# The next batch's norm cut into twelve pieces over three attention steps, and x loaded first in the setup

### Which function is being tuned?

```python
x = x + mamba(layernorm(x))        # 1
x = x + ffn(layernorm(x))          # 2

def mamba(x):                      # _norm(v, axes): minus mean, over sqrt(var + eps)
    h  = _norm(x, (1, 2)) @ w_in.T + b_in          # one mean and variance for the batch element
    h0 = h
    hc = conv1d_3_taps(h) + conv_b
    h  = silu(_norm(hc, (seq,)))
    Bm, Cm = h @ w_B.T + b_B, h @ w_C.T + b_C
    Delta  = softplus((h @ w_d1.T + b_d1) @ w_d2.T + b_d2)
    states = scan over seq of exp(-Delta*A) and Delta*h*Bm, for 16 states
    y = sum over states of states*Cm + D*h
    return _norm(y * silu(h0), (seq,)) @ w_out.T + b_out + x

def ffn(x):
    xn = rmsnorm(x, gamma1)
    q, k, v = 16 heads of 64; rope(q, k); causal softmax attention
    attn_out = ctx @ o_w + o_b + xn
    an = rmsnorm(attn_out, gamma2)
    return shared_expert(an) + top3_of_31_experts(an) + an + attn_out
```

### What does the change do?

In the setup, x of batch 0 is loaded first. The loads that the first chain needs (`early`) have a semaphore of their own, and so have the positions. The barrier behind the setup is gone. VectorE does the norm of x first, then the small tables, the angles and the turns of the sine before the moments of the convolution, and the turns of the cosine behind its norm. ScalarE takes sine and cosine behind the state scan of batch 0 and loads the exponential table again afterwards; the sign goes into the sine as its scale.

In attention of batches 0 to 2, the norm of the next x moves from slots 0, 1, 2, 4 and 6 of step 7 to twelve pieces in steps 4, 5 and 6, each behind the row minima of its slot. GpSimd's inverse roots move with it. In step 7, x0 is turned in slots 0 and 2 instead of 5 and 9, and the input product stands in slots 4 and 6 instead of 10 and 13. Parts of the diff left out here are tile declarations, semaphore names and counts of the barrier at each batch's end.

```diff
@@ -93,7 +93,7 @@
 
 X_PAIR = 10
 X_ALL = X_PAIR * PAIRS + 4
-X0_AT, IN_AT, KEEP_X0_AT = (5, 9), (10, 13), (7, 9)
+X0_AT, IN_AT, KEEP_X0_AT = (0, 2), (4, 6), (1, 3)
 PROLOGUE_X = 6
 PROJ_AT = (0, 2, 4, 6)
 PROLOGUE_BANK = (7, 4, 5, 6)
@@ -102,8 +102,10 @@
 PV_NEW_AT, PV_OLD_AT = (11, 12), (1, 3, 5, 7)
 
 TILE_AT = {14: (4, 5), 15: (6,)}
-NORM_AT = (0, 1, 2, 4, 6)
-SUM_SLOT = 3
+NORM_AT = {(4, 1): ("stats", 0, 3), (4, 3): ("stats", 3, 6), (4, 5): ("stats", 6, 8), (4, 11): ("moments",),
+           (5, 3): ("rows", 0, 3), (5, 5): ("rows", 3, 6), (5, 11): ("rows", 6, 8), (5, 12): ("sums", 0),
+           (5, 13): ("sums", 1), (6, 0): ("partial",), (6, 3): ("global",), (6, 12): ("shift",)}
+ROOT_STEP, SUM_STEP, SUM_SLOT = 4, 6, 2
 HIGH_AT = {4: (0, 0, 0), 5: (0, 0, 1), 6: (0, 1, 0), 7: (0, 1, 1), 9: (1, 0, 0), 10: (1, 0, 1), 11: (1, 1, 0), 13: (1, 1, 1)}
 FIRST_HIGH_AT = {0: (1, 0, 0), 1: (1, 0, 1), 2: (1, 1, 0), 3: (1, 1, 1)}
 LOW_AT = {7: (0, 0), 8: (0, 1), 12: (1, 0), 14: (1, 1)}
@@ -132,14 +134,14 @@
     if kind == "proj":
         return base + k + (2 if first else 0)
     if kind == "old":
-        return base + ((1, 4) if last else (4, 7))[k]
+        return base + 4 + k + (0 if last else (0, 2)[k])
     if kind == "vals":
         return base + k + (6 if first else 5)
     if kind == "x0":
-        return base + 2 * k
+        return base + k
     if kind == "in":
-        return base + (3, 6)[k]
-    return base + ((5, 7) if last else (8, 9))[k]
+        return base + 2 + k
+    return base + (6 if last else 8) + k
 
 
 def program(nc, ins, out):
...
@@ -414,18 +415,17 @@
             return t.rearrange("p i d -> p (i d)")
 
 
-        loads = [(ident[:, :], ins["c_ident"]), (masks32[:, :, :], ins["c_masks"]), (fold32[:, :], ins["c_fold"]),
-                 (resets[:, :], ins["c_resets"].broadcast_to((P, TILES * EXPERTS))),
-                 (w_in[:, :], ins["w_in"]), (w_conv[:, :, :], ins["conv_w"]), (w_bc[:, :], ins["w_bc"]),
-                 (b_bc[:, :], ins["b_bc"].broadcast_to((P, 2 * STATES))), (w_d1[:, :], ins["w_d1"]), (w_d2[:, :], ins["w_d2"]),
+        early = [(cols[:, :], ins["cols"]), (ident[:, :], ins["c_ident"]), (w_in[:, :], ins["w_in"]), (w_conv[:, :, :], ins["conv_w"]),
+                 (masks32[:, :, :], ins["c_masks"]), (fold32[:, :], ins["c_fold"]), (w_bc[:, :], ins["w_bc"]),
+                 (b_bc[:, :], ins["b_bc"].broadcast_to((P, 2 * STATES))), (w_d1[:, :], ins["w_d1"]), (w_d2[:, :], ins["w_d2"])]
+        EARLY_IN = 16 * len(early)
+        loads = [(resets[:, :], ins["c_resets"].broadcast_to((P, TILES * EXPERTS))),
                  (w_out[:, :], ins["w_out"]), (w_router[:, :], ins["router_w"]), (b2_all[:, :], ins["b2"]),
                  (v_w[:, :], ins["v_w"]), (o_w[:, :, :], ins["o_w"]),
                  (router_b[:, :], ins["router_b"].broadcast_to((P, EXPERTS))),
                  (v_b[:, :], ins["v_b"].broadcast_to((P, HEADS * HD)))]
-        loads += [(rows[:, i, :], ins["rows"][i:i + 1, :].broadcast_to((P, P))) for i in range(4)]
+        loads = [(rows[:, i, :], ins["rows"][i:i + 1, :].broadcast_to((P, P))) for i in range(4)] + loads
         ALL_IN = 16 * len(loads)
-
-        first_loads = [(cols[:, :], ins["cols"]), (pos[:, :], ins["c_pos"].broadcast_to((P, SEQ)))]
 
         P_STEPS = 5
 
@@ -435,12 +435,12 @@
                 sp.dma_start(xin[:, :, :], ins["x"][bass.ds(i, 1), :, :].rearrange("o (i p) d -> p (o i) d", p=P)
                              ).then_inc(x_in, 16)
 
-            for dst, src in first_loads:
-                sp.dma_start(dst, src).then_inc(first_in, 16)
             load_x(0)
+            for dst, src in early:
+                sp.dma_start(dst, src).then_inc(early_in, 16)
+            sp.dma_start(pos[:, :], ins["c_pos"].broadcast_to((P, SEQ))).then_inc(pos_in, 16)
             for dst, src in loads:
                 sp.dma_start(dst, src).then_inc(weights_in, 16)
-            part_end(sp, 1)
             for b in range(BATCH):
                 if b + 1 < BATCH:
                     sp.wait_ge(p_step, P_STEPS * b + 1)
...
@@ -513,20 +513,17 @@
         def _(pool):
             for s, c in CREDITS:
                 pool.sem_inc(s, c)
-            pool.memset(nmb[:, :], 0.0)
-            pool.memset(neg_half[:, :], -0.5)
-            pool.memset(mean_of[:, :], 1.0 / P)
-
-            pool.memset(hpad[:, 0:1], 0.0)
+            pool.memset(neg_half[:, :], -0.5).then_inc(p_setup, 1)
+            pool.memset(mean_of[:, :], 1.0 / P).then_inc(p_setup, 1)
+            pool.memset(hpad[:, 0:1], 0.0).then_inc(p_setup, 1)
             pool.memset(hpad[:, SEQ + 1:SEQ + 2], 0.0).then_inc(p_setup, 1)
-            pool.wait_ge(p_setup, 1)
+            pool.wait_ge(p_setup, 4)
             for i in range(2):
                 pool.memset(k_low[i][0][HD:P, :].bitcast(F32), 0.0).then_inc(p_setup, 1)
-            pool.wait_ge(p_setup, 3)
+            pool.wait_ge(p_setup, 6)
             for i in range(2):
                 pool.memset(k_low[i][1][0:HD, :].bitcast(F32), 0.0).then_inc(p_setup, 1)
-            pool.wait_ge(p_setup, 5)
-            part_end(pool, 1)
+            pool.wait_ge(p_setup, 8)
 
             def inverse_root(at, of):
 
@@ -543,6 +540,8 @@
 
                 pool.wait_ge(tok_ready, 2 * b + 1)
                 steps.link(pool.tensor_tensor(both(resid[:, :, :]), both(xin[:, :, :]), both(x0[:, :, :]), ALU.add))
+                if b == 0:
+                    pool.wait_ge(weights_in, ALL_IN)
                 steps.link(pool.tensor_tensor(resid[:, :, :], resid[:, :, :],
                                               b_out_r.unsqueeze(1).broadcast_to((P, TILES, P)), ALU.add))
 
@@ -614,11 +613,9 @@
                                            ALU.subtract).then_inc(low_p, 1)
                         pool.wait_ge(low_p, 2 * m + h + 1 + 4)
 
-                def input_roots():
-                    inverse_root(root_at(b, R_NEXT), slice(0, TILES))
-                    pool.wait_ge(rstd_ready, root_at(b, R_NEXT))
-                    inverse_root(root_at(b, R_NEXT_ALL), slice(0, 1))
-                    pool.wait_ge(rstd_ready, root_at(b, R_NEXT_ALL))
+                def input_root(k, of):
+                    inverse_root(root_at(b, k), of)
+                    pool.wait_ge(rstd_ready, root_at(b, k))
 
                 def step(p, par, first):
                     n = b * PAIRS + p
@@ -627,6 +624,8 @@
                     for c in range(HALVES):
                         prepare(p + 1, 1 - par, c, lambda k: x_at(p, "proj", k, first, False),
                                 lambda: widen(n, 0, None if first else x_at(p, "old", 0, False, False)) if c else None)
+                        if (p, c) == (SUM_STEP, 0) and b + 1 < BATCH:
+                            input_root(R_NEXT_ALL, slice(0, 1))
 
                 pool.wait_ge(xn_split, 2 * b + 2)
                 pool.wait_ge(y_stored, 16 * b + 16)
@@ -646,10 +645,10 @@
                         step(p, 1 - k, False)
                         if p + 2 < PAIRS:
                             split_pair(p + 2, r + 1 + k, 1 - k, x_at(p, "proj", 0, False, False))
+                        if p == ROOT_STEP and b + 1 < BATCH:
+                            input_root(R_NEXT, slice(0, TILES))
                 n = b * PAIRS + PAIRS - 1
                 widen(n - 1, 1, x_at(PAIRS - 1, "proj", 0, False, True) - 2)
-                if b + 1 < BATCH:
-                    input_roots()
                 widen(n, 0, x_at(PAIRS - 1, "old", 0, False, last_of(b)))
                 widen(n, 1, x_at(PAIRS - 1, "own", 0, False, last_of(b)))
 
...
@@ -755,6 +749,8 @@
                 for c in range(2):
                     take(10 + c, 96, bc3[:, c * HALF:(c + 1) * HALF], ACT.Identity)
                 act.wait_ge(delta_ready, b + 1)
+                if b == 0:
+                    act.wait_ge(v_setup, V_SMALL)
                 act.wait_ge(a_taken, b * A_OUTS + 12 + 2)
                 act.sem_inc(passed, 1)
                 for r in range(0, STATES // 2):
@@ -767,10 +763,17 @@
 
                         act.wait_ge(cs_ready, n + 1)
                         act.activation(c_rows[:, k, :], banks(4), ACT.Copy).then_inc(c_taken, 1)
+                if b == 0:
+                    act.wait_ge(v_setup, V_ANGLES)
+                    act.activation(sin_t[:, :], turns[:, 0, :], ACT.Sin, scale=sign[:, :]).then_inc(a_setup, 1)
+                    act.activation(cos_t[:, :], turns[:, 1, :], ACT.Sin).then_inc(a_setup, 1)
+                    act.preload_act_table_set("natural_log_exp_and_others")
                 for c in range(2):
                     take(12 + c, P, gT[:, c * HALF:(c + 1) * HALF], ACT.Identity)
                 for c in range(2):
                     act.wait_ge(a_out, b * A_OUTS + 14 + c + 1)
+                    if b == 0:
+                        act.wait_ge(gammas_ready, 1)
                     act.activation(xn_high[:, cols_of(c)], ps[:, c, :], ACT.Identity, scale=gammas[:, 0:1])
```

(116 more changed lines are left out.)

### What did one profiled run look like?

One profiled execution on the slowest core, in us unless ns is written; L12 is line 12 of the kernel. 1 busy time (PEld: TensorE's weight loads), 2 busy tenths in 40 slices (PEclk: granted clock), 3 DMA queues, 4 the chain that ended last, 5 costly groups with the idle time before them and its releaser, 6 DMA issues. The chain is left out here.

```text
span 2247.1 us, 33201 instructions
## 1 busy us (share of the span) xinstructions
PE 1943.8 (87%) x10218; PEld 1300.2 (58%) x10218; DVE 1620.2 (72%) x3001; ACT 1459.2 (65%) x2909; POOL 948.8 (42%) x909
## 2 busy tenths in 40 slices
PE   3759999889985999988988699998898679999798
PEld 1236676657524767665742567676574256676566
DVE  4867777658696777766768777775777877776587
ACT  2528777657652878765765477775675367777576
POOL 2555353234365443413436635341443564352243
PEclk9879999989987999998989799999998989999899
DMA  2001111001101111100110111110010011010011
GB/s 80 1 21 43 28 37 32 8 22 41 38 0 34 30 39 26 39 10 20 41 31 0 43 29 37 33 28 15 22 40 15 1 42 43 22 41 20 20 35 33
DMA packets 63328, 64.09 MB, mean 29 GB/s; under 512 B 12104, under 2 KB 46256, under 8 KB 63152
## 3 DMA queue, kind: packets, MB, share of 16 engines
q1 hardware_dynamic: 63152, 61.96, 10.5%
HBM read 26.26 MB, written 2.10 MB: 13 GB/s over the span
## 5 line engine op out<-in xcount | busy, mean ns | idle before, releaser
L787 ACT ACTIVATE probs<-ps,least 128x640 f32<-128x640 f32 (+7 forms) x512 | 380.6, 743 | 85.9 <-DVE least L1134 74.6
L799 ACT ACTIVATE probsT<-ps 128x512 f32<-128x512 f32 (+3 forms) x768 | 348.4, 491 | 120.3 <-PE ps L1504 111.9
L1504 PE MATMUL ps<-ident,probs 128*128 128x128 f32 x2304 | 349.2, 277 | 11.8 <-ACT probsT L799 4.5
L1494 PE MATMUL ps<-k_high,q_split 128*128 128x512 f32 (+3 forms) x768 | 303.6, 395 | 54.5 <-DVE q_split L1124 37.0
L1504 PEld LDWEIGHTS ps<-ident,probs 128*128 128x128 f32 x2304 | 271.3, 141 | 51.8 <-issue 22.6
L509 POOL TENSOR_SCALAR inverse_wide<-inverse 128x512 f32<-128x512 f32 x64 | 39.7, 621 | 545.8 <-DVE inverse L1145 545.8
L1141 DVE TENSOR_REDUCE least<-ps 128x1 f32<-128x640 f32 (+3 forms) x256 | 262.2, 1024 | 8.8
L1515 PE MATMUL ps<-probsT,vals 128*64 128x512 f32 (+3 forms) x1408 | 265.4, 498 | 0.4
L1495 PE MATMUL ps<-k_low,q_split 128*128 128x512 f32 (+3 forms) x768 | 261.5, 353 | 0.0
L1494 PEld LDWEIGHTS ps<-k_high,q_split 128*128 128x128 f32 x768 | 147.9, 193 | 177.6 <-ACT probs L787 85.7
L870 ACT ACTIVATE hid<-ps,cols 128x512 f32<-128x512 f32 x256 | 176.3, 689 | 112.6 <-PE ps L1341 112.2
(11 more groups left out here) (222 smaller groups left out, 3996.3 us busy)
## 6 DMA issues: line engine op xcount, KB each, us to landing
roped<-turned SPq DMA_DIRECT2D x512, 64.0 KB, 2.0
w<-in_w SPq DMA_DIRECT2D x128, 128.0 KB, 2.0
w_pair<-in_w_pairs SPq DMA_DIRECT2D x32, 128.0 KB, 2.6
xin<-in_x SPq DMA_DIRECT2D x4, 512.0 KB, 4.3
out<-acc SPq DMA_DIRECT2D x4, 512.0 KB, 3.2
pos<-in_c_pos SPq DMA_DIRECT2D x1, 512.0 KB, 4.7
v_w<-in_v_w SPq DMA_DIRECT2D x1, 512.0 KB
o_w<-in_o_w SPq DMA_DIRECT2D x1, 512.0 KB
```

What stands on the lines that cost most here:

```text
L787: act.activation(probs[:, t % 2, 0:width(t)], banks(2 * (t % 2))[:, 0:width(t)], ACT.Exp, bias=least[:, t:t + 1], scale=-1.0, accum_out=ro ...
L799: act.activation(dst, ps[:, T_BANK + g % 2, 0:k1 - k0], ACT.Copy).then_inc(t_taken, 1)
L1494: pe.matmul(o, q, k_high[par][h][:, k0:k1], start=True, stop=False)
L1504: made = pe.transpose(ps[:, T_BANK + g % 2, at - k0:at - k0 + P], probs[:, t % 2, at:at + P], ident[:, :])
```

### What were the times without the change?

| | |
|---|---|
| time, median of 3 runs | 2251.11 us (2248.17 to 2252.59) |
| profiled execution | 2248.88 us, span 2247.1 us |
| PE (TensorE matmul) busy | 1943.8 us, 87% |
| DVE (VectorE) busy | 1620.2 us, 72% |
| ACT (ScalarE) busy | 1459.2 us, 65% |
| POOL (GpSimd) busy | 948.8 us, 42% |

### Did it help?

New time over old: 0.985, so faster.

The changed kernel takes 2217.32 us (2209.93 to 2219.44, 4 runs) against 2251.85 us (2248.17 to 2257.84, 4 runs) before: a ratio of 0.985, interval 0.983 to 0.9869, or 34.5 us. The profiled execution took 2219.41 us.

What follows compares the result with a forecast made beforehand. The prediction took a late-starting serial chain to set the setup's time, and waits for the norm's chain to lengthen three last attention steps. Sum: 2251.1 - 17.5 - 13.5 = 2220 us, range 2211 to 2229 us.

Steps and rivals of the forecast that it cites:

- Setup, forecast 17.5 us: Ahead of the first batch: loading x first and dropping the barrier starts the norm at about 5.2 us, taking 17.5 us off.
- The angles in the holes: Setup: angles go into two VectorE holes; about 8.4 us of work before the convolution result against 9.70, little or nothing back.
- The waits of the norm's chain in the last step: Last attention step, batches 0 to 2: 4.5 of 8.6 us extra are waits between VectorE, GpSimd and TensorE, mostly removable.
- The four TensorE jobs: Last attention step, batches 0 to 2: jobs that stay in the step, about 4 x 1.02 us of the 8.6 us extra.
- The pieces in steps 4 to 6: Norm pieces spread over three attention steps behind the row minima should mostly fit VectorE's holes; no cost in the sum.
- The strongest way to the other side: Steps 4 to 6: delayed row minima and lower clock lose some 12 us per batch, giving 2256 us; chance of slower 0.01.
- the 13.5 us of the last steps: Last attention step of batches 0 to 2: 4.5 us of waits removed in each, 13.5 us for three batches.

### Why was the prediction right, and where its terms were off?

The cause of the gain is idle time taken away in two places: about 17.7 us ahead of the first batch, and about 6.5 us net per batch at three batch boundaries, together 37 us by the traces. The runs gave 34.5 us (2251.85 to 2217.32; by the interval of the ratio, 29 to 38). The forecast was 31 us, 2220 us in all. Each part timed alone bears out the split, if roughly: with only the setup changed the kernel took 2231.67 us, with only the attention part 2230.04, beside 2248.09 before on the same chip. That is 16 us (interval 10 to 22) and 19.6 us (14 to 25), where 17.5 and 13.5 had been forecast.

**Setup, forecast 17.5 us: held.** The forecast took the distance between the landing of x and the old start of its norm. The norm did start at 4.98 instead of 22.76 us. The pair of traces of before and after seems to say otherwise, since the first scan ends only 13.45 us earlier (128.59 to 115.14). That pair compares an execution with a quick convolution with one with a slow convolution. Two kernels with the old setup had convolutions of 5.42 and 7.66 us from the same start, and their scans ended at 128.59 and 132.94 us. Two with the new setup had 5.42 and 7.56 us, and ended at 110.93 and 115.14. Quick against quick the gain is 17.66 us, slow against slow 17.80. A third with the new setup had 7.15 us and 114.54. No run separates the earlier load of x, the new order on VectorE and the missing barrier.

**What differs is TensorE's clock.** In the slow executions the first items of the convolution follow each other at 0.85 us instead of 0.43, the distance also seen where the granted clock is 0.50, and the products behind it are slow as well. The granted clock column reads 1.00 there; it shows nothing under 1.00 before about 32 us in any of the traces, so in this stretch durations have to be read instead. With extra products in TensorE's idle times ahead of the norm and behind the convolution, the input product took 1.98 us instead of 3.78 and the convolution 5.42, and the scan ended at 109.86 us; that was a single execution. The Trainium skill, page "TensorE: Matmul & The Clock Gate", section "What's actually happening", says that how many slow products come before the clock rises varies between runs of the same kernel; the traces agree, with about none of the convolution's twelve items slow in two and four or five in three.

**The angles in the holes, forecast to cost little or nothing: held.** The small tables, ang and the first set of turns took 7.5 us (16.26 to 23.72), where 8.4 was estimated; VectorE still waited 4.45 us for the convolution, and 2.31 us with the quick one. The second set of turns, two of whose instructions were slowed, ran past its hole. With the quick convolution TensorE then waited 2.38 us for VectorE's parts of B and C (`bc_parts`), against 0.59 before; but from the start of the convolution to the end of the scan it took 88.63 us against 88.51. Sine and cosine behind the scan cost little too: from the gate multiplication to slot 1 of step 4 the first batch took 183.99 us after and 183.77 before.

**The waits of the norm's chain in the last step, forecast 4.5 us per batch: held, and somewhat larger in batches 1 and 2.** With the norm moved and everything else left in its old slots, the first half of batch 0's last step fell from 20.59 to 15.75 us, by 4.84. In the old kernel VectorE waited 2.7 us for GpSimd's root in the middle of its order, the row minima stood behind that wait, and ScalarE and TensorE waited for them in turn. TensorE was idle for 4.25 us, and behind that it ran at the lower clock for a while: the granted clock was 0.50 from 430 to 432 us, and its busy time in the half was 0.60 us more than with the norm moved, where the clock read 1.00 throughout. The forecast used batch 0's step for all three; the steps of batches 1 and 2 were longer in the old kernel (39.55 and 40.28 us), and there the same move took 5.63 and 6.02 us off. Whether cutting the norm into pieces or moving it behind the row minima did the work was not separated: no run leaves it in the last step behind the row minima.

**The four TensorE jobs, charged in full at 4.1 us per batch: mis-sized.** The forecast held that the two turns of x0 and the two halves of the input product cost 1.02 us each wherever they stand. That was the duration of half an input product; a turn of x0 takes 0.60 us in these steps (1.06 at the lower clock). In the old slots (5, 9, 10 and 13), with the norm gone, the four jobs and ScalarE's copies lengthened the step from 30.53 us (the bare step) to 34.27, by 3.7 us: near the charge. In the early slots (0, 2, 4 and 6) the step takes 32.24 us, but one of the four jobs now stands ahead of it. Counted over the last four steps together, where nothing drops out, the early slots save 1.2 to 1.6 us per batch, which the forecast had put down as unavoidable. Of the late slots' cost, 1.5 us is idle time of TensorE in the second half, and by the waits it stood there for ScalarE's turned probabilities; ScalarE has its longest exponentials in that half and copied the product out as well. That its copies caused the wait was not tested by themselves.

**The pieces in steps 4 to 6, for which nothing was charged: held within the scatter.** The stretch from slot 1 of step 4 to slot 1 of step 7 takes 108.1 to 109.1 us in the six cases without the pieces (mean 108.5), and 108.4 to 108.8 us in the three with the pieces and the product in its old slots. The nine cases of the full attention change have 108.8 to 110.2 us (mean 109.5), but those hold the first turn of x0 as well. In steps 4 to 6 of batch 0 in the old kernel VectorE was busy for 81.0 of 108.1 us, and pieces of at most a few us behind the row minima fit.

By the traces the forecast's 31 us become 37 by three differences: 0.2 us more from the setup, about 4.4 us from the early slots over three batches, and about 1.5 us because the waits, with the pieces' cost taken off, came to 15.0 us instead of 13.5. The medians of the runs have only 34.5 of it; where the setup's clock alone can move an execution by 4.35 us, a difference of 2.6 us between traces and medians can't be assigned. The strongest way to the other side, 12 us lost per batch in steps 4 to 6, did not come. Its sum was also at odds with itself: it gave nothing back but the setup's 17.5 us and yet took the 13.5 us of the last steps off; without them it comes to 2270 us and not 2256.

### What carries over to other kernels?

Where engines run fixed programs, a chain that hops between engines should be cut at its hops, and each piece put in an earlier slot behind what the others wait for: the cost can then be far under both its latency and its busy time. Here the chain cost 4.8 us in the last step of batch 0 and, in pieces, nothing that stands out of the scatter, although VectorE was busy 5 us longer in steps 4 to 6 (86.0 us instead of 81.0). Where the work must stay in a step, try the slots in which no engine that the busiest one waits for is itself full; here that was worth 1.2 to 1.6 us per batch. And choose the border of a stretch so that no work crosses it: by the last step alone the same move seemed to give 2.0 us. Before explaining a difference of a few us between two traces, compare a stretch whose code is identical in both: here the same setup differed by 4.35 us between two executions.

### What did the runs show of the hardware?

- Identical code from an identical start ended 4.35 us apart (128.59 and 132.94 us), and the products of TensorE that ran at half the rate account for it (about 4.5 us), in a setup where TensorE has short jobs between waits.
- Behind 4.24 us without work TensorE's granted clock fell: 0.67 in the first 2 us after it and 0.50 in the next 2, and 1.00 again by 434 us (last attention step of batch 0, kernel before).
- Two VectorE instructions of the second set of turns took about four times as long while GpSimd added two tiles, as the timeline of the changed kernel shows beside the same operation at 17.80 us:

```profile
17.80 0.69 DVE L933 TENSOR_SCALAR whole<-ang 128x1024 f32<-128x1024 f32 x1
...
32.62 2.35 POOL L542 TENSOR_TENSOR resid<-xin,x 128x1024 f32<-128x1024 f32 x1
...
32.89 2.63 DVE L933 TENSOR_SCALAR whole<-ang 128x1024 f32<-128x1024 f32 x1
...
35.05 2.67 POOL L545 TENSOR_TENSOR resid<-resid,rows 128x1024 f32<-128x1024 f32 x1
...
35.55 2.72 DVE L934 TENSOR_SCALAR whole<-whole 128x1024 f32<-128x1024 f32 x1
```

  The Trainium skill, page "GPSIMD Engine Reference", section "Specifications", says that GpSimd shares its SBUF interfaces with VectorE, with contention for VectorE instructions in a two-port mode or with two SBUF inputs. That the two contend agrees with the 0.69 and 2.63 us; in which mode this instruction runs, no run here shows. GpSimd's first addition took 2.35 us with and without VectorE beside it, its second 2.67 us instead of 2.34, so VectorE paid most.
